# Cross-attention's SP queue reordered: context, then q, then the next sequence's K

## The chip, the cores and the metric

The kernel runs on one core of one Trainium2 chip. The metric is the device time of one execution in microseconds (us); the median of three is compared. A second figure, the span, is the part of one profiled execution from its first to its last instruction on the engines.

## The reference

One decoder layer with post-normalisation over 16 sequences of 100 tokens, width 256: a Mamba block (selective scan), cross-attention over 361 context tokens per sequence, and a mixture of 8 experts with two of them for each token. The change lies in the cross-attention:

```python
# v = k = ctx_1024 (16, 361, 256), q = x (16, 100, 256); H = 16 heads of DEPTH = 16
qh = _split_heads(q @ wq + bq)
kh = _split_heads(k @ wk + bk)
vh = _split_heads(v @ wv + bv)
logits = jnp.einsum('bhqd,bhkd->bhqk', qh, kh) / jnp.sqrt(jnp.asarray(DEPTH, jnp.float32))
logits = logits + mask * -1000000000.0
attn = jax.nn.softmax(logits, axis=-1)
out = jnp.einsum('bhqk,bhkd->bhqd', attn, vh)
out = out.transpose(0, 2, 1, 3).reshape(q.shape[0], -1, D)
return out @ wo + bo
...
x = _layernorm(x + _L0_xattn_ref(ctx_1024, ctx_1024, x, mask_1x1xSxS2_fk1, ...), axis=-1)
```

## The kernel before

The kernel has three stages, one after the other: `stage_a` (the scan block and the projections of q, to about 485 us), `stage_b` (cross-attention, to about 881 us) and `stage_c` (the experts). Only `stage_b` is touched, and in it only the program of SP, the engine that issues all of this stage's DMAs.

**The loop.** `stage_b` treats one sequence per body. `sequences` writes a `lead`, bodies 0 and 1 unrolled, a hardware loop with bodies 2 to 13 (two in each turn, `s` = 0 and 1, `s` being the half of every double buffer that the body's own sequence uses), and bodies 14 and 15 unrolled. Each body has four steps (`j` = 0 to 3) of four heads. In a step TensorE (PE) multiplies attention by V (`times_v`, `o_ps` L1454), computes the step's last two scores and the next step's first two (`scores`, L1425) and transposes probabilities (`turn`, L1438); VectorE (DVE) takes row maxima (`mask_and_max`, L1285), ScalarE (ACT) the exponentials (L1211), and both copy transposed probabilities out (L1293, L1202).

**Work for later sequences in body b.** PE computes K of sequence b+2 in two halves, "K0" in step 1 and "K1" in step 2 (`keys`, L1410, four matmuls each); for K0 it waits until the context of b+2 is in `ctxT[s]`, the buffer `early` of the trace's names. V of b+1 comes from `ctxT[1 - s]` (`values`, L1418), V1 and V2 in step 3. Behind K0 in step 1 stands the output projection of b-1 (`project`, L1473), which waits for `oT` of DVE (L1311). In step 3 PE also computes the first two scores of b+1 (`first_scores`), for which it waits for the spread K of b+1 (`k4`, `k` in the trace) and for the masked q of b+1 (`qm`). GpSimd (POOL) makes `qm` from `q4` (`q` in the trace) by two multiplications (`masked_q`, L1161), once q is loaded and the scores of body b-1 are done. `q4` is single, so q of b+1 is loaded after `masked_q` of b.

**K's way round.** ACT and DVE split K into a high and a low part in `k_sb` (L1194, L1337); SP stores them to HBM (`store_k`, four DMAs of 180.5 KB to `k_parts`), and loads them back spread over partitions (`load_k`, eight DMAs of 180.5 KB into `k4`).

**SP's order in a body before.** Wait until V2 of sequence b is computed (`misc_full`), then load the context of b+2 (361 KB); wait for `qm` of b, then load q of b+1 (four DMAs of 100 KB); load a part of the experts' weights `w1` (512 KB, first used in `stage_c`); store the halves of K of b+2 as DVE frees them; wait until all scores of body b are done (`s_full`), then until the stores have landed (`k_stored`), and load K of b+2 into `k4[s]`. SP executes these in order: what stands behind a wait is not issued before it ends. Each semaphore wait before `load_q`, `store_k` and `load_k` is marked by `alone`, an increment that keeps waits apart.

**The lead.** SP loads q of sequence 0, stores and loads K of 0, stores and loads K of 1, then stores q of the last four sequences (`end.store_q`, L252, two DMAs of 400 KB, once DVE has finished it at L211) and waits until that store has landed (`q_stored`). Then body 0 begins.

Of the kernel before, what the change touches and what calls it, by code (L numbers as in the profile page):

```python
# [895 lines left out]
HEADS = 16  # L896
# [11 lines left out]
def wait(eng, semaphore, value):  # L908

    if not isinstance(value, int) or value > 0:  # L910
        eng.wait_ge(semaphore, value)
# [5 lines left out]
def load_contexts(sp, dram, shared, ctx_loaded, b, s):  # L917

    sp.dma_start(shared.ctxT[:, s], dram["ctxT"][b].rearrange("(c p) t -> p c t", p=P)).then_inc(ctx_loaded[s], 16)
# [16 lines left out]
def stage_b(pr, x1, shared, q_parts, q_stored, k_parts, ident, lg, w1, w1_loaded, w_loaded, ctx_loaded):  # L936
# [7 lines left out]
    with ExitStack() as ctx:  # L944
# [3 lines left out]
        def sem(name):  # L948
            return pr.sem(ctx, name)
# [40 lines left out]
        s_full, s_taken, nmx_ready, p_ready = sem("s_full"), sem("s_taken"), sem("nmx_ready"), sem("p_ready")  # L990
# [67 lines left out]
        def sequences(eng, lead, body, tail):  # L1058

            lead(Seq(0, -1))  # L1060
            for s in range(2):
                body(Seq(0, s), s)
            with eng.Fori(1, SEQS // 2 - 1) as it:
                for s in range(2):
                    body(Seq(it, s), s)
            for s in range(2):
                body(Seq(SEQS // 2 - 1, s), s)
            tail(Seq(SEQS // 2, 0))
# [4 lines left out]
        def alone(eng):  # L1073

            eng.sem_inc(met[eng.engine], 1)

        STORES = DC * 2 * 16
# [9 lines left out]
        @block.sync  # L1087
        def _(sp):
            def load_q(seq, b):
                wait(sp, qm_ready, seq.count(1, 1))  # L1090
                alone(sp)
                for m, part in enumerate((0, 0, 1, 1)):
                    sp.dma_start(q4[m * PAIR:(m + 1) * PAIR].bitcast(F32),
                                 q_parts[part, :, bass.ds(b * STEPS, STEPS)].rearrange("(t r) n -> r t n", r=PAIR)
                                 ).then_inc(q_loaded, 16)

            def store_k(seq, s, name, o, before):
                seq.wait_freed(sp, f"{name}K{o}")
                alone(sp)
                if o == 0:  # L1100
                    wait(sp, k_loaded[s], before)
                for part in range(2):
                    sp.dma_start(k_parts[s, part, o * P:(o + 1) * P], k_sb[:, part, o].bitcast(F32)).then_inc(k_stored, 16)

            def load_k(s, stored):
                sp.wait_ge(k_stored, stored)
                for o in range(DC):
                    rows, pairs = slice(o * P, (o + 1) * P), slice(o * P // PAIR, (o + 1) * P // PAIR)
                    for m, part in enumerate((0, 1, 0, 1)):
                        sp.dma_start(k4[m * PAIR:(m + 1) * PAIR, s, pairs, 0:KEYS].bitcast(F32),  # L1110
                                     k_parts[s, part, rows].rearrange("(t r) k -> r t k", r=PAIR)
                                     ).then_inc(k_loaded[s], 16)

            def lead(seq):
                load_q(seq, 0)
                for s, name in enumerate(("", "next ")):
                    for o in range(DC):
                        store_k(seq, s, name, o, 0)
                    load_k(s, STORES * (s + 1))
                end.store_q(sp, QUADS - 1)  # L1120
                sp.wait_ge(q_stored, 32 * QUADS)

            def body(seq, s):

                if seq.makes(2):
                    sp.wait_ge(misc_full, Seq(seq.it, seq.s - 1).use("V2")[0] + 1)
                    load_contexts(sp, dram, shared, ctx_loaded, seq.count(1, 2), s)
                if seq.makes(1):
                    load_q(seq, seq.count(1, 1))

                expert = slice(seq.it, seq.it + 1) if isinstance(seq.it, int) else bass.ds(seq.it, 1)
                sp.dma_start(w1[:, expert, s], dram["L0_ffn_W1"][expert, s * P:(s + 1) * P].rearrange("e p f -> p e f")
                             ).then_inc(w1_loaded, 16)
                if seq.makes(2):
                    for o in range(DC):
                        store_k(seq, s, "", o, seq.it * SPREADS + SPREADS)
                    alone(sp)
                    sp.wait_ge(s_full, seq.count(HEADS, HEADS))
                    alone(sp)
                    load_k(s, seq.count(STORES, 3 * STORES))  # L1140

            sequences(sp, lead, body, lambda seq: None)
            for s in range(2):
                sp.wait_ge(ctx_loaded[s], 16 * (SEQS // 2))
                sp.wait_ge(k_loaded[s], SPREADS * (SEQS // 2))
            sp.wait_ge(q_loaded, 16 * 4 * SEQS)
# [900 lines left out]
```

## Time and profile before

| | us |
|---|---|
| median of three runs | 1238.41 |
| lowest and highest | 1237.25, 1239.38 |
| the profiled execution, its own time | 1238.37 |
| its span | 1236.7 |
| PE, DVE, ACT, POOL busy in the span | 932.8, 767.8, 541.9, 588.6 |
| bodies 1 to 13, from K0 to K0 of the next (12 of them), mean | 22.45 |

PE's clock has two levels, 1.2 and 2.4 GHz; the profile gives the granted share of the higher one, so 0.50 is the lower level throughout. In a timeline a row is one run of equal instructions: start, length, engine, line, operation, output and inputs, count, and in brackets how long the engine stood idle before and what ended that. PEld is the loading of weights, which overlaps PE. SPq rows are DMA issues: the length is the time of issuing, not that of the transfer.

### The profile page before, as it was taken

The page shows a single profiled execution, that of the slowest core. Times are in us where ns is not written, and L with a number is a line of the kernel's source. Part 1 is how long each engine was busy: PE and PEld are TensorE (multiplying, and loading weights), DVE is VectorE, ACT ScalarE, POOL GpSimd, SP SyncE. Part 2 cuts the span into 40 slices and gives each one's busy share as a digit, 9 for nine tenths or more (in the row PEclk, how much of TensorE's full clock was granted, in tenths as well). Part 3 has the DMA queues.
Part 4 walks back from the last instruction along what each step waited for, and adds up shares of the span by engine and source line. Part 5 has one row for each costly group of instructions (what it writes and reads, how often), then busy time and mean ns, then how long its engine had stood idle before and what let it go on. Part 6 is the DMA issues. An engine that isn't in the chain of part 4 may idle for free. (4 is left out here: it accounts for less than half of the span.)

```text
span 1236.7 us, 19156 instructions
## 1 busy us (share of the span) xinstructions
PE 932.8 (75%) x5658; PEld 671.5 (54%) x5659; DVE 767.8 (62%) x1517; ACT 541.9 (44%) x1400; POOL 588.6 (48%) x324
## 2 busy tenths in 40 slices
PE   6577678768867778698898998987303999999920
PEld 2233344334333434477677777776302999999920
DVE  3589979989898886377687877877410111111136
ACT  3456436643843552365555656655100332232211
POOL 0678897797879895122222322221065222232145
PEclk9699889989988888799999999999556999999975
DMA  3920220041035001757657667570462111111123
GB/s 110 344 72 26 109 93 2 18 180 41 2 132 170 1 27 55 177 135 168 164 127 180 149 157 174 138 176 33 156 212 63 35 37 35 38 38 34 34 62 106
DMA packets 94002, 124.00 MB, mean 100 GB/s; under 512 B 27652, under 2 KB 85400, under 8 KB 93832
## 3 DMA queue, kind: packets, MB, share of 16 engines
q1 hardware_dynamic: 83928, 112.35, 32.0%
q0 software_dynamic: 4096, 6.57, 1.9%
q10 hardware_dynamic: 5936, 4.57, 1.1%
q8 instruction: 19, 0.31, 0.1%
q14 instruction: 23, 0.19, 0.1%
HBM read 94.71 MB, written 28.75 MB: 100 GB/s over the span
## 5 line engine op out<-in xcount | busy, mean ns | idle before, releaser
L891 PE MATMUL y_ps<-hb,ident 128*128 128x400 f32 x512 | 224.4, 576 | 110.9 <-POOL hb L516 105.2
L508 POOL TENSOR_TENSOR hb<-w,Bs 128x1600 f32<-128x1600 f32 x64 | 230.5, 3602 | 44.0 <-DVE w L791 40.2
L891 PEld LDWEIGHTS y_ps<-hb,ident 128*128 128x128 f32 x512 | 102.2, 212 | 219.8 <-POOL hb L516 142.0
L633 ACT ACTIVATE dA<-w,decay 128x400 f32<-128x400 f32 x256 | 142.0, 587 | 158.6 <-DVE hb L765 109.0
L1211 ACT ACTIVATE prob<-prob,nmx 100x361 f32<-100x361 f32 x256 | 150.6, 589 | 120.4 <-DVE nmx L1298 120.4
L1779 ACT ACTIVATE hT<-hT_ps,b1c 128x128 f32<-128x128 f32 x256 | 69.7, 383 | 222.8 <-PE hT_ps L1962 222.8
L1285 DVE CUSTOM_DVE_ANT_0 prob<-s_ps,early 100x361 f32<-100x361 f32 x256 | 126.1, 530 | 53.0 <-PE s_ps L1425 49.4
L516 POOL TENSOR_TENSOR hb<-hb,Cs 128x800 f32<-128x800 f32 x64 | 129.5, 2024 | 61.8 <-DVE hb L757 61.8
L1161 POOL TENSOR_SCALAR qm<-q,early 128x800 fp32r<-128x800 f32 x32 | 72.7, 2284 | 157.5 <-DMA q<-q_parts 137.3
L1752 POOL COPY early<-w 128x2048 f32 x32 | 60.5, 1893 | 159.7 <-PE hT_ps L1962 159.7
L1962 PEld LDWEIGHTS hT_ps<-scratch,early 128*128 128x128 f32 x1024 | 120.8, 194 | 3.5 <-issue 1.9
L1962 PE MATMUL hT_ps<-scratch,early 128*128 128x128 f32 x1024 | 121.3, 277 | 1.3 <-DVE scratch L1898 1.3
L757 DVE TENSOR_TENSOR_SCAN dA<-dA,hb 128x800 f32<-128x800 f32 x64 | 116.2, 1815 | 7.6 <-ACT dA L633 7.6
L757 DVE TENSOR_TENSOR_SCAN hb<-dA,hb 128x800 f32<-128x800 f32 x64 | 115.9, 1811 | 5.1 <-POOL hb L508 3.8
L1971 PE MATMUL y_ps_c<-w,hT 128*128 x512 | 115.9, 379 | 0.9 <-DVE y_sb L1914 0.9
L1971 PEld LDWEIGHTS y_ps_c<-w,hT 128*128 128x128 f32 x512 | 94.8, 190 | 12.9 <-issue 1.3
L1454 PE MATMUL o_ps<-pT,v 128*32 128x100 f32 (+1 forms) x1536 | 81.2, 258 | 21.2 <-ACT pT L1202 20.1
L1898 DVE COPY scratch<-x_ps 128x256 f32<-128x256 f32 x33 | 14.0, 425 | 125.1 <-PE x_ps L1950 125.1
L1454 PEld LDWEIGHTS o_ps<-pT,v 128*32 128x32 f32 (+1 forms) x1536 | 67.5, 113 | 36.3 <-DVE pT L1293 23.0
L1425 PE MATMUL s_ps<-k,qm 128*100 128x362 f32 x256 | 80.2, 391 | 2.7 <-DVE mx L1285 2.6
L1438 PE MATMUL t_ps<-ident,prob 100*128 100x100 f32 (+1 forms) x768 | 80.4, 255 | 1.9 <-ACT prob L1211 1.9
L1438 PEld LDWEIGHTS t_ps<-ident,prob 100*128 100x128 f32 (+1 forms) x768 | 77.9, 154 | 4.2 <-ACT prob L1211 2.4
(229 smaller groups left out, 1314.8 us busy)
## 6 DMA issues: line engine op xcount, KB each, us to landing
k<-k_parts SPq DMA_DIRECT2D x128, 180.5 KB, 4.3
Bs<-bc_rows SPq DMA_DIRECT2D x16, 800.0 KB, 4.4
Cs<-bc_rows SPq DMA_DIRECT2D x16, 800.0 KB, 6.3
k_parts<-k_sb SPq DMA_DIRECT2D x64, 180.5 KB, 2.4
w<-in_L_ffn_W SPq DMA_DIRECT2D x16, 512.0 KB, 6.7
w<-in_L_ffn_W SPq DMA_DIRECT2D x8, 1024.0 KB, 12.5
q<-q_parts SPq DMA_DIRECT2D x64, 100.0 KB, 5.8
early<-in_ctxT SPq DMA_DIRECT2D x16, 361.0 KB, 6.3
```

Source lines behind the costliest of these rows:

```text
L508: pool.tensor_tensor(hb[:, V % HB_RING:V % HB_RING + 2], du[:, q % 2, half(gp)].unsqueeze(1).to_broadcast(shape), Bs[:, n:n + 2].unsqueeze ...
L516: pool.tensor_tensor(hb[:, V % HB_RING], hb[:, V % HB_RING], Cs[:, n].unsqueeze(1).to_broadcast([P, HALF, QT]), ALU.mult).then_inc(hc_pool, 1)
L633: ins = act.activation(dA[V % 2][:, i * QT:(i + 1) * QT], delta[:, q % 2, g], ACT.Exp, scale=decay[:, g, n:n + 1])
L757: dve.tensor_tensor_scan(h if by_pool(V) else decays, decays, h, 0.0, ALU.mult, ALU.add).then_inc(scan_done, 1)
L891: ins = pe.matmul(y_ps[i][:, 0:QT], ident[:], hb[:, V % HB_RING, i], start=False, stop=(n == STATES - 1))
L1211: ins = act.activation(prob[:, j % 2, h], prob[:, j % 2, h], ACT.Exp, bias=nmx[:, j % 2, h:h + 1], accum_out=rsum[:, s, HG * j + h:HG * j ...
L1285: dve.tensor_tensor_reduce(prob[:, j % 2, h], s_ps[h % 2][0:STEPS, 0:KEYS], mask[:], 1.0, -3.0e38, ALU.add, ALU.max, mx[:, j % 2, h:h + 1] ...
L1425: pe.matmul(s_ps[h % 2][0:STEPS, 0:KEYS_EVEN], qm[:, s, head], k4[:, s, head * HD // PAIR], start=True, stop=True).then_inc(s_full, 1)
L1438: ins = pe.transpose(t_ps[n][0:rows, h * STEPS:(h + 1) * STEPS], prob[:, (j + 1) % 2, h, at:at + rows], ident[0:STEPS, 0:STEPS])
L1454: ins = pe.matmul(o_ps[at + PAIR * m:at + PAIR * (m + 1), c * STEPS:(c + 1) * STEPS], v[0:rows, s, n, pair, i:i + 2].rearrange("p a r -> p ...
L1962: ins = pe.matmul(hT_ps[s][f // 4][:, (f % 4) * P:(f % 4 + 1) * P], w1_tile[:, s, c, f * P:(f + 1) * P], xTt[:, s, c], start=(c == 0), sto ...
L1971: ins = pe.matmul(y_ps[:, 0:D], hT[:, 1 - s, c], w2[:, bass.ds(e, 1), c, :].rearrange("p a d -> p (a d)"), start=(c == 0), stop=(c == FC - 1))
```

## The change

SP's program of `stage_b` gets another order. In `lead`, K of sequence 1 is stored but no longer loaded. In a body, K of b+2 is no longer loaded at the end into `k4[s]`; in its place K of b+1 is loaded into `k4[1 - s]` after the context and q, ahead of `w1`, behind a wait for the scores of body b-1. So the loads of a sequence's K stand one body later than before, and behind the context and q. The number of DMAs and their sizes stay as they are, and the other engines' programs do not change.

```diff
                 for s, name in enumerate(("", "next ")):
                     for o in range(DC):
                         store_k(seq, s, name, o, 0)
-                    load_k(s, STORES * (s + 1))
+                    if s == 0:
+                        load_k(s, STORES)
                 end.store_q(sp, QUADS - 1)
                 sp.wait_ge(q_stored, 32 * QUADS)
...
                 if seq.makes(1):
                     load_q(seq, seq.count(1, 1))
+                    wait(sp, s_full, seq.count(HEADS))
+                    alone(sp)
+                    load_k(1 - s, seq.count(STORES, 2 * STORES))
...
                 if seq.makes(2):
                     for o in range(DC):
                         store_k(seq, s, "", o, seq.it * SPREADS + SPREADS)
-                    alone(sp)
-                    sp.wait_ge(s_full, seq.count(HEADS, HEADS))
-                    alone(sp)
-                    load_k(s, seq.count(STORES, 3 * STORES))
```

SP's queue from the lead's first q load through body 0, before (L1093 q, L1103 K's stores, L1110 K's loads, L252 the last q store, L919 the context, L1132 the experts' weights):

```order
L1093 DMA q<-q_parts 32x8x100 x4
L1103 DMA k_parts<-k_sb 128x361 x4
L1110 DMA k<-k_parts 32x4x361 x8
L1103 DMA k_parts<-k_sb 128x361 x4
L1110 DMA k<-k_parts 32x4x361 x8
L252 DMA q_parts<-w 128x2x400 x2
L919 DMA early<-in_ctxT 128x2x361
L1093 DMA q<-q_parts 32x8x100 x4
L1132 DMA w<-in_L_ffn_W 128x1024
L1103 DMA k_parts<-k_sb 128x361 x4
L1110 DMA k<-k_parts 32x4x361 x8
```

The same stretch of SP's queue now:

```order
L1093 DMA q<-q_parts 32x8x100 x4
L1103 DMA k_parts<-k_sb 128x361 x4
L1110 DMA k<-k_parts 32x4x361 x8
L1103 DMA k_parts<-k_sb 128x361 x4
L252 DMA q_parts<-w 128x2x400 x2
L919 DMA early<-in_ctxT 128x2x361
L1093 DMA q<-q_parts 32x8x100 x4
L1110 DMA k<-k_parts 32x4x361 x8
L1136 DMA w<-in_L_ffn_W 128x1024
L1103 DMA k_parts<-k_sb 128x361 x4
```

The eight loads of K of sequence 1 have moved from ahead of the last q store to behind body 0's q load, and the loads at the body's end are gone (they stand in body 1).

SP's queue in the loop's second body (`s` = 1), from its last q loads to its end, before:

```order
L1093 DMA q<-q_parts 32x8x100 x2
L1132 ISA
L1132 DMA w<-in_L_ffn_W 128x1024
L1048 REGISTER_ALU
L1103 DMA k_parts<-k_sb 128x361 x2
L1048 REGISTER_ALU
L1103 DMA k_parts<-k_sb 128x361 x2
L1138 REGISTER_ALU
L1106 REGISTER_ALU
L1110 DMA k<-k_parts 32x4x361 x8
```

And now:

```order
L1093 DMA q<-q_parts 32x8x100 x2
L911 REGISTER_ALU
L1106 REGISTER_ALU
L1110 DMA k<-k_parts 32x4x361 x8
L1136 ISA
L1136 DMA w<-in_L_ffn_W 128x1024
L1048 REGISTER_ALU
L1103 DMA k_parts<-k_sb 128x361 x2
L1048 REGISTER_ALU
L1103 DMA k_parts<-k_sb 128x361 x2
```

The eight K loads stood last in a body, ahead of the next body's context; now they stand between q and `w1`, and the next context follows K's stores directly.

## Rows read from the trace of the kernel before

**Rows 1.** Windows of two bodies: span, busy us (instructions), granted clock, DMA share, GB/s.

```profile
589.10:613.00 23.90, 19.99 (x195) 16.21 (x195) 18.18 (x61) 13.91 (x45) 5.63 (x4) 1.00 0.68 163
613.00:636.50 23.50, 21.55 (x195) 17.20 (x195) 15.70 (x52) 11.45 (x37) 5.64 (x4) 0.93 0.56 137
```

**Rows 2.** Waits of 540 to 860 us: total, times, longest.

```profile
POOL qm L1161 <- DMA q<-q_parts: 106.0, 12, 9.9
...
PE misc_b L1410 <- DMA early<-in_ctxT: 9.0, 13, 2.0
```

**Rows 3.** Timeline of PE at K0 of bodies 1, 4, 6, and body 6's K1.

```profile
543.59 1.48 PE L1410 MATMUL misc_b<-early 128*128 128x361 f32 x4 [1.31 <-DMA early<-in_ctxT]
...
612.98 1.63 PE L1410 MATMUL misc_b<-early 128*128 128x361 f32 x4 [2.05 <-DMA early<-in_ctxT]
...
658.44 1.48 PE L1410 MATMUL misc_b<-early 128*128 128x361 f32 x4 [0.20 <-DMA early<-in_ctxT]
...
663.29 0.69 PE L1425 MATMUL s_ps<-k,qm 128*100 128x362 f32 x2
663.82 1.38 PE L1410 MATMUL misc_b<-early 128*128 128x361 f32 x4
```

**Rows 4.** Timeline of all engines around body 6, 648 to 671 us.

```profile
648.20 3.64 SPq L1110 DMA_DIRECT2D k<-k_parts  x8
...
652.52 0.41 SPq L919 DMA_DIRECT2D early<-in_ctxT  x1
...
653.26 1.82 SPq L1093 DMA_DIRECT2D q<-q_parts  x4
...
657.59 0.65 PE L1425 MATMUL s_ps<-k,qm 128*100 128x362 f32 x2
...
658.94 0.36 DVE L1311 TENSOR_TENSOR oT<-o_ps,inv_sb 128x200 f32<-128x200 f32 x1
...
659.75 1.02 PE L1473 MATMUL misc_b<-early,oT 128*100 128x256 f32 x4
...
660.40 4.54 POOL L1161 TENSOR_SCALAR qm<-q,early 128x800 fp32r<-128x800 f32 x2 [8.08 <-DMA q<-q_parts]
...
660.71 1.23 PE L1454 MATMUL o_ps<-pT,v 128*32 128x100 f32 x24
...
670.19 0.69 PE L1425 MATMUL s_ps<-k,qm 128*100 128x362 f32 x2
```

**Rows 5.** Timeline of PE in body 14, which has no K0.

```profile
833.83 0.65 PE L1425 MATMUL s_ps<-k,qm 128*100 128x362 f32 x2
835.51 1.11 PE L1473 MATMUL misc_b<-early,oT 128*100 128x256 f32 x4 [1.04 <-DVE oT L1311]
```

**Rows 6.** Timeline of all engines from the lead into body 1, 499 to 534 us.

```profile
499.85 2.02 SPq L1103 DMA_DIRECT2D k_parts<-k_sb  x4
...
504.84 0.63 DVE L211 SCALAR_TENSOR_TENSOR w<-t_ps,w 128x400 fp32r<-128x400 f32 x1 [0.71 <-ACT w L244]
...
505.94 3.85 SPq L1110 DMA_DIRECT2D k<-k_parts  x8
...
509.88 0.93 SPq L252 DMA_DIRECT2D q_parts<-w  x2
...
512.35 0.91 PE L1425 MATMUL s_ps<-k,qm 128*100 128x362 f32 x2
...
516.72 0.37 SPq L919 DMA_DIRECT2D early<-in_ctxT  x1
...
520.09 2.77 PE L1410 MATMUL misc_b<-early 128*128 128x361 f32 x4 [6.83 <-DMA early<-in_ctxT]
...
533.41 0.69 PE L1425 MATMUL s_ps<-k,qm 128*100 128x362 f32 x2
```

**Rows 7.** DMA issues of 640 to 800 us: KB each, median us to landing.

```profile
k<-k_parts SPq DMA_DIRECT2D x56, 180.5 KB, 4.4
...
early<-in_ctxT SPq DMA_DIRECT2D x7, 361.0 KB, 6.1
```

## The prediction

> **What bounds the kernel now.** I read the windows by body first. In cross-attention PE works 20.0 us of the 22.5 that a body takes [rows 1]; no other engine comes near it throughout. So I asked what ends PE's idle time. The waits view has one entry that a DMA order can touch: K0's matmuls wait for the context 13 times between 540 and 860 us, 9.0 us in all, the longest 2.0 [rows 2]. POOL's 106.0 us of waiting for q stand in the same view, but that is POOL's own idle time, and whether PE pays for it is a question of slack, below. The third reading is the opening: in body 0 PE stands idle for 6.83 us for the same reason [rows 6]; it lies outside the window of rows 2. K0's waits are thus 15.8 us, and the timeline tells why the context is late. In body 6 it is issued at 652.52, behind eight K loads that take SP from 648.20 to 651.84, and PE finds it landed at 658.44 [rows 3, 4].
>
> **Steady bodies: when the context comes now.** It must wait for V2 of the sequence, since V2 reads the same buffer. V2's matmuls end just ahead of the next body's first two scores, one body of 22.0 us ahead of those of 670.19 [rows 4], so at about 648.2. So the issue moves from 652.52 to about 648.4, some 4 us earlier, and nothing big is queued ahead of it. Its landing took 5.9 us here and 6.1 in the median [rows 7]; with the longest of these it lands at 654.5. PE is ready for K0 at 658.24, when the scores of 657.59 end. The cover is 3.7 us even without a faster landing. The wait goes in all 13 bodies: **9.0 us**.
>
> **Its edges.** A waited-for K0 costs more than the idle time shown. The scores ahead of K1 start at 663.29 and K1 at 663.82, 0.53 later, with the weights loaded under the scores, and K1 takes 1.38, K0 1.48 [rows 3]. K0 unblocked would start at 657.59 + 0.53 = 658.12 instead of 658.44. Next in line is the output projection, 1.31 behind K0 [rows 3, 4], so 659.43 from that side, perhaps 659.34 with the shorter K0. From the other side it waits for `oT`: body 14 has no K0, and there the projection starts 1.68 after those scores and has waited 1.04 for `oT` [rows 5]; for body 6 that means 659.27. So it starts at 659.35 to 659.45 instead of 659.75. That is 0.3 to 0.4 for a wait of 0.20: 0.1 to 0.2 beyond the wait, on which I take 0.15. The next block, `o_ps` at 660.71, follows in PE's order. Thirteen bodies give **2.0 us**; the bounds are 0, if `oT` ends up the later one by as much, and 3.4 at 0.26 each (0.16 of overlap and 0.10 of a shorter K0).
>
> **A stretch at the lower clock.** The body of 613.00 has 21.55 us of PE work where its neighbour has 19.99, the same instructions, at a granted clock of 0.93 [rows 1]. It begins with the longest wait, 2.05 us [rows 3]; after the shorter ones the clock stayed at 1.00. With the wait gone I expect the clock to hold 2.4 GHz: **1.5 us**, bounds 0 and 1.6.
>
> **Body 0.** Before: SP has K's stores out at 501.87 and finds them landed at 505.94, 4.1 us after the last issue; it issues eight loads until 509.79, then the q store until 510.81, and waits for it until 516.72, 5.9 us, as it goes behind those loads; then the context, 3.4 us from issue to PE's start at 520.09 [rows 6]. Now the q store goes as soon as DVE has finished q, at 505.47, with nothing ahead but the K stores. It is out at 506.4. For its landing I have two rows: 4.1 us (0.72 MB of stores, nothing behind them) and 5.9 us (0.8 MB behind 1.44 MB of loads). The first is the nearer case. So q is stored at 510.5, the context issued then and landed at 514.0; PE has finished the scores at 513.26. The wait shrinks from 6.83 to 0.7: **6.1 us**. With 5.9 us it would be 2.5 and the gain 4.3; with no wait left 6.8.
>
> The Trainium skill, "DMA: Bandwidth & Descriptors", section "Anatomy of one DMA", puts a DMA's fixed part at about 2 us, most of it the receipt of the last write, and the section "Where 436 GB/s comes from" names the peak rate. By these an estimate for the 0.8 MB is 2.0 + 1.8 = 3.8 us from the first issue, which would leave no wait and give 6.8 instead of 6.1. No row here shows so fast a pair of stores; the nearest took 4.1 us from its last issue, for less data, and I go by that.
>
> **What is moved behind.** The K loads lose their lead of a body. Eight issues take 3.64 us. In body 6 the context (0.65 with the step to q) and the q loads (1.82) go first, so K is issued from about 651.0 to 654.7. One landing takes 4.4 us in the median, and 6.1 is the context's with 1.44 MB ahead of it [rows 7]; K is in by 659 to 661. PE asks for it at 670.19 less the gain: 9 us of slack. In body 0 K goes out from 513.0 to 516.9, lands by 523, and PE asks at 533.41 - 6.1 = 527.3: 4 us. Neither is paid for. The store's wait for `k_stored` leaves the path too: K has been stored for 2 us or more by then. SP's new wait for the scores of body b-1 is met when it is reached, because V2, for which SP waited just before, is computed behind those scores. `w1` follows K at 654.7 and is first used in `stage_c`; the stores of K of b+2 come only after K0 is computed and split, past 660, when SP has long been free, so they are not held up.
>
> q comes 4 us earlier, and POOL starts at 655 to 656 instead of 660.40. Before, `qm` was ready at 664.94 and asked for at 670.19 [rows 4], so PE had 5 us of slack: worth **0**. It could cost a little if POOL's work now falls on DVE operations in the chain to `oT`; I give that nothing, and it is inside the bound of the edges.
>
> **The sum.** 9.0 + 2.0 + 1.5 + 6.1 = 18.6 us. PE's order behind K0 is full to the end of the body, and what waits (`o_ps` for copies of ACT, the projection for `oT`) hangs on PE's scores and moves with them. The experts begin after the last sequence, so the gain passes through. The profiled execution took 1238.37 us, its span 1236.7, and the median is 1238.41, so one sum serves both: 1238.4 - 18.6 = 1219.8.
>
> **The rivals.**
> - *The chain through DVE and ACT takes over.* For: in step 1 `oT` is nearly as late as PE already, 659.27 against 659.4. If that holds up each body so that half of the steady waits and no edges come back, the gain is 6.1 + 1.5 + 4.5 = 12.1 and the time 1226.3. Against: in steps 2 and 3 of body 6 PE shows no wait for ACT or DVE but for the router. 10%.
> - *Body 0 gains little.* The q store's landing is set by traffic already in flight, and SP waits for it all the same. With 0 to 4 us in body 0 the gain is 12.5 to 16.5: 1222 to 1226. 13%.
> - *More than the sum.* In body 0 PE works at the lower clock when K0 starts: K0 takes 2.77 us there and 1.38 at the upper level [rows 3, 6]. If the clock recovers sooner now, because PE pauses less, K0 and the block behind it save up to 2.4 us more: 1216 to 1218. 13%.
> - *Slower: K comes too late.* The mechanism is PE's wait for K ahead of the first scores in step 3. It decides from the point where the eight loads land more than 9 us later than I have them in a steady body, and to outweigh 18.6 us over 14 bodies they must be 9 + 1.3 = 10.3 us late or more; at 12.5 us the loss is 3.5 in each, 49 in all less 18.6, so 1269. For: DMA engines are busy for 0.68 of a body [rows 1], and the context, q, K and `w1` are now one block of 2.7 MB. Against: at 163 GB/s, the mean of a body, that block takes 16.6 us and K's part ends before `w1`'s, at 13.5 us, still 8 us ahead of need. 3%.
> - *The change does nothing.* The context could be held by something that the change does not touch, V2 or SP's own issuing. V2 is there 4 us before the old issue, which leaves little room. 1238. 3%.
>
> **How the numbers follow.** The forecast has the remaining 58%, at 1218 to 1222. The range should reach from the better clock to the first two rivals: 1215.5 to 1227; it leaves out the slower case, the empty one and the ends of the tails. A measurement of this kernel tells 0.2%, 2.5 us, from no change. All cases but the last two are faster by more than that: 0.94; same 0.03; slower 0.03.
>
> **What would show it.** In the trace after: no wait of K0's matmuls for the context in bodies 1 to 13, and at most 1 us in body 0; bodies of about 21.5 us instead of 22.45; the context issued right after V2; POOL's q products 4 to 5 us earlier in a body; no granted clock below 1.00 between 530 and 860 us. A wait of the scores (L1425) for K would prove me wrong at the slack, a wait of the projection for `oT` at the edges, and a body 0 whose context goes out after 513 us at the landing of the q store.

## The result and the profile after

The changed kernel takes 1224.72 us (median of four, 1224.66 to 1228.34) where the kernel before takes 1237.97 (median of four; 1238.41 were its first three). The ratio is 0.9901, 95% interval 0.9884 to 0.9919: 13.3 us faster by the medians, 10 to 14 by the interval. The forecast was 1219.8, or 18.6 us, with a range of 1215.5 to 1227. The time lies in the range but above the band of 1218 to 1222 that had the 58%, and the gain is 0.71 of what the sum gave. The profiled execution after is the slowest of its four, 1228.34 us with a span of 1226.7; outside cross-attention it is 3.1 us longer than the profiled execution before (below).

The waits of 540 to 850 us after (total, times, longest). The entry of K0 for the context, 9.0 us in 13 [rows 2], is gone; POOL's wait for q has fallen from 106.0 to 30.3; and PE's weight loads now wait in places for DVE.

```profile
POOL qm L1161 <- DMA q<-q_parts: 30.3, 12, 2.9
...
PEld misc_b L1473 <- DVE oT L1311: 5.3, 8, 1.3
...
PEld s_ps L1425 <- DVE mx L1285: 4.2, 15, 0.3
```

Windows of two bodies after (span, busy us of PE, PEld, DVE, ACT and POOL, granted clock, DMA share, GB/s), which answer to [rows 1]. The clock is 1.00 in these and at every moment from 530 to 850 us, and the DMA load is what it was.

```profile
581.92:604.21 22.29, 20.30 (x196) 16.16 (x195) 17.40 (x59) 13.09 (x43) 6.24 (x5) 1.00 0.66 163
669.96:692.01 22.05, 20.20 (x196) 16.12 (x195) 17.25 (x58) 13.05 (x43) 6.06 (x5) 1.00 0.64 162
```

The opening after, in the timelines of SP and PE, answers to [rows 6]. The q store goes out at 507.10 without K's loads ahead of it, the context at 512.64, and K0 waits 1.25 us instead of 6.83.

```profile
501.40 2.01 SPq L1103 DMA_DIRECT2D k_parts<-k_sb  x4
507.10 0.92 SPq L252 DMA_DIRECT2D q_parts<-w  x2
512.64 0.38 SPq L919 DMA_DIRECT2D early<-in_ctxT  x1
513.14 1.87 SPq L1093 DMA_DIRECT2D q<-q_parts  x4
515.12 3.70 SPq L1110 DMA_DIRECT2D k<-k_parts  x8
...
516.05 2.77 PE L1410 MATMUL misc_b<-early 128*128 128x361 f32 x4 [1.25 <-DMA early<-in_ctxT]
```

**Where the time went.** Four marks in both traces split `stage_b`: the K matmuls of the lead (497.12 before, 498.67 after), K0 of body 0, the scores ahead of K0 in bodies 1 and 13, and POOL's first instruction of `stage_c` (L1719, 881.38 and 869.90).

| stretch | before | after | difference |
|---|---|---|---|
| lead's K to body 0's K0 | 22.97 | 17.38 | -5.59 |
| to the scores ahead of K0, body 1 | 21.54 | 20.99 | -0.55 |
| twelve bodies, scores to scores | 270.40 | 264.29 | -6.11 |
| to the start of `stage_c` | 69.35 | 68.57 | -0.78 |
| sum | 384.26 | 371.23 | -13.03 |

The first 497 us are 1.55 us longer in this execution and the stretch from 881.38 or 869.90 on 1.5 us; the change touches neither. The opening gave nearly what was forecast (6.1). The steady bodies gave half (12.5 were forecast), and their part is the question.

**The stretch that did not shrink.** The operation `nmx` is DVE's negation of the row maxima of a step (100x4 elements, L1298), which ACT's exponentials of that step need. Body 6 before and body 7 after (the one nearest to it whose nmx of step 1 takes its usual 0.17 to 0.19 us), all engines, from the scores ahead of K0 to K1. Before (rows that did not stand ahead of the prediction):

```profile
657.80 0.17 DVE L1298 TENSOR_SCALAR nmx<-mx 100x4 f32<-100x4 f32 x1
...
658.01 0.60 ACT L1211 ACTIVATE prob<-prob,nmx 100x361 f32<-100x361 f32 x1 [1.75 <-DVE nmx L1298]
...
660.15 0.54 ACT L1194 ACTIVATE k_sb<-misc_b,early 128x361 fp32r<-128x361 f32 x1
...
660.72 0.59 DVE L1337 SCALAR_TENSOR_TENSOR k_sb<-misc_b,early,k_sb 128x361 fp32r<-128x361 f32 x1 [0.52 <-ACT k_sb L1194]
...
662.53 0.53 DVE L1285 CUSTOM_DVE_ANT_0 prob<-s_ps,early 100x361 f32<-100x361 f32 x1
```

After:

```profile
669.48 0.65 PE L1425 MATMUL s_ps<-k,qm 128*100 128x362 f32 x2
669.69 0.19 DVE L1298 TENSOR_SCALAR nmx<-mx 100x4 f32<-100x4 f32 x1
...
669.92 0.60 ACT L1211 ACTIVATE prob<-prob,nmx 100x361 f32<-100x361 f32 x1 [1.78 <-DVE nmx L1298]
669.96 1.38 PE L1410 MATMUL misc_b<-early 128*128 128x361 f32 x4
...
671.32 1.10 PE L1473 MATMUL misc_b<-early,oT 128*100 128x256 f32 x4
...
672.06 0.55 ACT L1194 ACTIVATE k_sb<-misc_b,early 128x361 fp32r<-128x361 f32 x1
...
672.64 0.59 DVE L1337 SCALAR_TENSOR_TENSOR k_sb<-misc_b,early,k_sb 128x361 fp32r<-128x361 f32 x1 [0.55 <-ACT k_sb L1194]
...
674.43 0.53 DVE L1285 CUSTOM_DVE_ANT_0 prob<-s_ps,early 100x361 f32<-100x361 f32 x1
...
675.03 0.86 PE L1425 MATMUL s_ps<-k,qm 128*100 128x362 f32 x2
675.73 1.38 PE L1410 MATMUL misc_b<-early 128*128 128x361 f32 x4
```

Measured from the scores: K0 starts at 0.48 instead of 0.85 and the projection at 1.84 instead of 2.16, as forecast. But ACT's copy of K stands at 2.58 (2.56 before), DVE's low part at 3.16 (3.13), the maxima of step 2 at 4.95 (4.94), and K1 at 6.25, where it was 6.23 with a wait of 0.20. ACT's copy of K stands in its queue behind three exponentials, which begin with nmx of step 1, and a copy of pT, and DVE's low part, residual and maxima stand behind that copy; PE's scores ahead of K1 need those maxima. This chain was already as late as PE. The other bodies of the kernel before say the same, by their wait for the context:

| wait of K0 before | 0.16 | 0.20 | 0.28 | 0.35 | 0.45 | 0.75 | 0.93 | 1.26 |
|---|---|---|---|---|---|---|---|---|
| scores to K1 | 6.23 | 6.23 | 6.26 | 6.32 | 6.43 | 6.72 | 6.90 | 7.24 |

Above 0.3 us the stretch is the wait plus 5.98; below it stays at 6.23 to 6.26. The exception is the body with the wait of 2.05, 9.66 us, which has the stretch at the lower clock. The floor was in the trace before the change. Over the 13 bodies the stretch sums to 88.46 us before and 82.57 after, 5.9 less. The forecast of 12.5 less amounts to 76.0. Thirteen times 6.23 is 81.0: the floor keeps 5.0 us. The remaining 1.6 us are bodies in which nmx takes longer than 0.17 us, the worst of them body 1:

```profile
534.83 4.55 POOL L1161 TENSOR_SCALAR qm<-q,early 128x800 fp32r<-128x800 f32 x2 [2.82 <-issue]
...
537.26 0.78 DVE L1298 TENSOR_SCALAR nmx<-mx 100x4 f32<-100x4 f32 x1
```

POOL's q products came earlier with q, and now run across nmx of step 1, on which the chain begins. Before the change they ran across nmx of step 2, which took 0.24 to 0.71 us in five of the bodies 1 to 13.

### The profile page after: what moved, and what is told of

It reads as the page before. It is cut to its first block and busy times, and to the rows that moved or that the text cites. A ratio compares the mean times of both kernels' runs of the same rounds, so it can differ in the third digit from the quotient of the medians.

```text
span 1226.7 us, 19137 instructions
## 1 busy us (share of the span) xinstructions
PE 940.1 (77%) x5658; PEld 673.1 (55%) x5659; DVE 766.2 (62%) x1517; ACT 540.9 (44%) x1400; POOL 589.1 (48%) x324
## 3 DMA queue, kind: packets, MB, share of 16 engines
q10 hardware_dynamic: 5936, 4.57, 1.1%
## 5 line engine op out<-in xcount | busy, mean ns | idle before, releaser
L891 PE MATMUL y_ps<-hb,ident 128*128 128x400 f32 x512 | 229.6, 587 | 106.8 <-POOL hb L516 101.2
L891 PEld LDWEIGHTS y_ps<-hb,ident 128*128 128x128 f32 x512 | 105.4, 219 | 219.5 <-POOL hb L516 139.1
L1171 POOL COPY inv_wide<-inv 100x256 f32<-100x256 f32 x16 | 6.4, 398 | 224.1 <-DVE inv L1306 224.1
L1971 PEld LDWEIGHTS y_ps_c<-w,hT 128*128 128x128 f32 x512 | 94.8, 190 | 12.9 <-issue 1.3
L1454 PE MATMUL o_ps<-pT,v 128*32 128x100 f32 (+1 forms) x1536 | 79.4, 254 | 21.5 <-ACT pT L1202 20.5
## 6 DMA issues: line engine op xcount, KB each, us to landing
w<-in_L_ffn_W SPq DMA_DIRECT2D x8, 1024.0 KB, 12.5
```

The source lines that it names most:

```text
L891: ins = pe.matmul(y_ps[i][:, 0:QT], ident[:], hb[:, V % HB_RING, i], start=False, stop=(n == STATES - 1))
L1454: ins = pe.matmul(o_ps[at + PAIR * m:at + PAIR * (m + 1), c * STEPS:(c + 1) * STEPS], v[0:rows, s, n, pair, i:i + 2].rearrange("p a r -> p ...
L1971: ins = pe.matmul(y_ps[:, 0:D], hT[:, 1 - s, c], w2[:, bass.ds(e, 1), c, :].rearrange("p a d -> p (a d)"), start=(c == 0), stop=(c == FC - 1))
```

## The experiments

Three names recur in the expectations. The chain theory says that the steady bodies are held by the chain through DVE and ACT just shown; the collision theory, that POOL's product lengthens nmx and the body with it; the order theory is the prediction's, by which PE's own order sets the body.

A table of what the traces and the timings gave stands first. "Stage" is the time from the lead's K matmuls to the first POOL instruction of `stage_c` in the profiled execution; "body" is the mean of twelve, from the scores ahead of K0 in body 1 to those in body 13. Three sets ran on different chips and times, each against its own runs of the kernel before (medians 1239.66, 1241.62 and 1242.25), which spread there from 1232 to 1251; ratios of one set are comparable: the first four experiments, the next four, and the last three.

| kernel | median us | ratio to before (interval) | stage | body |
|---|---|---|---|---|
| before | | 1 | 384.3 | 22.53 |
| changed kernel, first pair | 1224.72 | 0.9901 (0.9884 to 0.9919) | 371.2 | 22.02 |
| opening alone | 1236.63 | 0.9972 (0.9951 to 0.9994) | 384.2 | 23.24 |
| steady part alone | 1232.11 | 0.9944 (0.9923 to 0.9966) | 376.1 | 22.02 |
| K ahead of q | 1227.27 | 0.9899 (0.9876 to 0.9922) | 370.9 | 22.00 |
| K behind a store | 1269.2 | 1.0257 (1.023 to 1.0283) | 403.2 | 24.24 |
| changed kernel again | 1226.56 | 0.9876 (0.9852 to 0.99) | 373.2 | 21.99 |
| earlier copy of K | 1223.84 | 0.9861 (0.9837 to 0.9885) | 367.0 | 21.60 |
| the same in the kernel before | 1238.75 | 0.9989 (0.9963 to 1.0014) | 383.7 | 22.54 |
| q product held | 1224.81 | 0.9866 (0.9842 to 0.989) | 370.7 | 21.91 |
| copy and product | 1219.5 | 0.9815 (0.978 to 0.985) | 366.6 | 21.56 |
| context ahead of the q store's wait | 1225.31 | 0.9853 (0.9819 to 0.9886) | 369.6 | 21.98 |
| all three | 1218.97 | 0.9803 (0.977 to 0.9837) | 363.8 | 21.56 |

### The opening alone

```diff
                     for o in range(DC):
                         store_k(seq, s, name, o, 0)
-                    load_k(s, STORES * (s + 1))
+                    if s == 0:
+                        load_k(s, STORES)
...
                     load_q(seq, seq.count(1, 1))
+                if first(seq):
+                    load_k(1 - s, seq.count(STORES, 2 * STORES))
```

> Only the opening of the change: K of sequence 1 is loaded behind q in body 0, and every later body keeps the old order (K, context, q). Chain theory (the steady bodies' gain is cut by the path through ACT and DVE from nmx of step 1 to the scores ahead of K1, 6.23 us whatever PE does): body 0's wait of K0 falls from 6.83 to about 1.2 us as in the changed kernel, and this alone gives 5.5 to 6.5 us, 1231.5 to 1232.5 against 1238. Order theory of the prediction (the steady bodies give 12.5 us and the opening 6.1): the same here, 1232, so that the two differ in the run of the steady bodies alone. Rival (the opening gains nothing of its own, since the clock is at its lower level there either way): 1236 or more.

Measured: 0.9972, 3.5 us (0.7 to 6.1), less than the expected 5.5 to 6.5. In its trace K0 of body 0 does not wait at all, and the stretch up to it is 16.1 us instead of 23.0. But the stage as a whole is as long as before: the later bodies, in the old order, waited 12.9 us for the context in 12 waits, and after three of them PE's clock fell: its twelve bodies take 278.9 us where the kernel before takes 270.4. Two of the three, in PE's timeline of this kernel (lines 3 further down):

```profile
697.49 1.48 PE L1413 MATMUL misc_b<-early 128*128 128x361 f32 x4 [2.68 <-DMA early<-in_ctxT]
698.80 1.86 PE L1476 MATMUL misc_b<-early,oT 128*100 128x256 f32 x4
...
722.42 2.50 PE L1413 MATMUL misc_b<-early 128*128 128x361 f32 x4 [1.77 <-DMA early<-in_ctxT]
724.72 1.74 PE L1476 MATMUL misc_b<-early,oT 128*100 128x256 f32 x4
```

The projection takes 1.86 and 1.74 us there and 1.02 at the upper level [rows 4]. So the opening's part is real where it lies, and this one execution lost it again in bodies that keep the old order. Whether the earlier start makes the later waits worse or this was chance is open: the interval of the timing includes the expected 5.5 us, and also as little as 0.7, which would fit the rival. The trace has one more body for the floor: body 2 has the old order and no wait, and its stretch from scores to K1 is 6.23 us.

### The steady part alone

Against the kernel before:

```diff
                 if seq.makes(1):
                     load_q(seq, seq.count(1, 1))
+                    if not first(seq):
+                        wait(sp, s_full, seq.count(HEADS))
+                        alone(sp)
+                        load_k(1 - s, seq.count(STORES, 2 * STORES))
...
                         store_k(seq, s, "", o, seq.it * SPREADS + SPREADS)
-                    alone(sp)
-                    sp.wait_ge(s_full, seq.count(HEADS, HEADS))
-                    alone(sp)
-                    load_k(s, seq.count(STORES, 3 * STORES))
```

> Only the steady part: the lead loads K of sequence 1 as before, and from body 1 on K of the next sequence is loaded behind the context and q. Chain theory: K0 does not wait in bodies 1 to 13, but from the scores ahead of K0 to K1 there are still 6.23 us, and the run saves 6 to 7.5 us (1230.5 to 1232). Order theory of the prediction: 12.5 us (1225.5). With the opening's run the two savings should add to that of the change, 13.2.

Measured: 0.9944, 6.9 us (4.2 to 9.5), and a stage of 376.1 against 384.3, 8.1 less. The 12.5 us of the prediction lie outside the interval, and the 6 to 7.5 of the chain theory inside. Scores to K1 is 6.22 to 6.24 us in the seven bodies with nmx at 0.17. Part of the trace's 8.1 is body 0, whose wait was 5.29 in this execution and 6.83 before. With the opening's 3.5 the two parts add to 10.4 us by the ratios, where the whole change has 12.3 in its first pair: less, but within the intervals.

### K's loads ahead of q's

```diff
                 if seq.makes(1):
-                    load_q(seq, seq.count(1, 1))
                     wait(sp, s_full, seq.count(HEADS))
                     alone(sp)
                     load_k(1 - s, seq.count(STORES, 2 * STORES))
+                    load_q(seq, seq.count(1, 1))
```

> The changed kernel with K's loads ahead of q's: context, K, q. If the context's place alone counts, 1224.7 as the changed kernel, and POOL's q products start about where they did before the change (2.8 to 3.2 us after the scores ahead of K0), so that they no longer fall on nmx of step 1 (0.17 us throughout) but may fall on nmx of step 2. Collision theory (POOL's product beside the small DVE operation nmx of step 1 lengthens it from 0.17 to as much as 0.78 us and the body by the same): 1.0 to 1.6 us faster than the changed kernel, 1223.3 to 1223.8. If q's earlier place is worth something of its own: slower than 1224.7.

Measured: 0.9899, in its set 12.5 us (9.7 to 15.4). There is no context wait in bodies 1 to 13, so it is the context's place that removes it; q's earlier place is worth nothing that can be told. POOL's product starts 3.4 to 5.0 us after the scores, nmx of step 1 takes 0.17 us in all bodies, and scores to K1 is 6.22 to 6.24 in bodies 2 to 13, as the collision theory says. The 1.0 to 1.6 us did not come: nmx of step 2 is long instead (0.34 to 0.83 us in ten bodies), and a body takes 22.00 us. The collision moved, and its cost with it.

### K's loads behind a store

```diff
                 if seq.makes(2):
-                    for o in range(DC):
-                        store_k(seq, s, "", o, seq.it * SPREADS + SPREADS)
+                    store_k(seq, s, "", 0, seq.it * SPREADS + SPREADS)
+                if seq.makes(1):
+                    wait(sp, s_full, seq.count(HEADS))
+                    alone(sp)
+                    load_k(1 - s, seq.count(STORES, 2 * STORES))
+                if seq.makes(2):
+                    store_k(seq, s, "", 1, seq.it * SPREADS + SPREADS)
```

The loads between context and `w1` are taken out.

> The changed kernel with K's loads moved further back, behind the stores of K0's half, to find where the slower rival begins. They are issued 4.1 to 7.8 us after the scores ahead of K0, the second half's stores behind them, and PE asks for K 12.2 us after those scores. The landing of the last load in the trace of the changed kernel comes some 4.4 us after its issue: 12.2 us, at the edge. Both theories: a wait of 0 to 1 us in each body, 1224.7 to 1238. If the slack is as large as the prediction put it (9 us for loads issued at -3 us), the edge is where this run stands; no wait at all would mean more slack than that, several us in each body less.

Measured: 1.0257, by the medians 30 us slower than the kernel before, so some 44 us slower than the changed kernel, where both theories had 0 to 13. Its profiled execution is the fastest of its eight (1256.64), and its stage is 32 us longer than that of the changed kernel. SP and PE at one of its bodies (lines 2 further down in the lower part):

```profile
687.67 3.67 SPq L1110 DMA_DIRECT2D k<-k_parts  x8
...
697.32 0.57 PE L1427 MATMUL s_ps<-k,qm 128*100 128x362 f32 x2 [1.62 <-DMA k<-k_parts]
```

The last load lands 6.0 us after its issue (687.67 + 3.67 to 697.32), not 4.4, the median of all eight in [rows 7], and PE waited 1.62 us there. In the 13 bodies PE waited 23.2 us for K, at most 2.59, and bodies take 23.3 to 25.6 us. Of the rest of the 32 us three stretches at the lower clock are a part (601 to 605, 649 to 656 and 844 to 847 us); the remainder was not taken apart. In the changed kernel the loads of this body position are issued 5.8 to 2.2 us ahead of the scores ahead of K0; with 6.0 us for the landing they are in 3.8 us after them, 8.8 us before they are asked for at 12.6 (657.59 to 670.19 in [rows 4]). This run, 10.7 us later, is 1.9 us past the edge, near the wait of 1.62. So the slower rival has its mechanism, and the changed kernel is some 8.8 us from it. Its own trace says the same: in bodies 1 to 13 the last load of K lands 3.3 to 5.0 us after the scores, 7.6 to 9.3 us before PE asks.

### The changed kernel again

> The changed kernel once more, beside the kernels of this set: 1224.7, and in its trace a body of 22.0 us, 6.23 us from the scores ahead of K0 to K1 where nmx of step 1 takes 0.17 us, and longer by as much as that operation is longer.

Measured: 1226.56, ratio 0.9876. In bodies 2 to 13 scores to K1 follows nmx of step 1: 6.22 to 6.24 where it takes 0.17 us, 6.32 at 0.26, 6.38 at 0.32, 6.42 at 0.36, 6.74 at 0.67. Behind body 13 this execution takes 71.4 us where the first takes 68.6. There, in the first step of body 14, nmx took 0.68 us beside POOL's product, PE paused 1.65 us, and the clock was at its lower level from 821.0 to 824.4.

### ACT's copy of K earlier, in the changed kernel

```diff
-                    if h == HG - 1 and 1 <= j <= DC and seq.makes(2):
+                    if h == HG - 2 and 1 <= j <= DC and seq.makes(2):
                         copy_k(seq, "", j - 1, seq.count(STORES, 2 * STORES))
```

> The changed kernel with ACT's copy of K moved ahead of the third exponential of steps 1 and 2 (it stood ahead of the fourth): 0.78 us earlier on the chain that leads through ACT's copy, DVE's low part, the residual and the maxima to the scores ahead of K1. Chain theory: K1 comes 0.4 to 0.5 us earlier in each of 13 bodies, until PE's own work (5.7 to 5.8 us) is the limit: 4 to 6 us less than the changed kernel, 1219 to 1221. If PE's own order sets the body's length: no change, 1224.7. If ACT is the limit (the copy now stands ahead of an exponential that PE's transposition waits for): slower.

Measured: in the trace, a body of 21.60 instead of 21.99 us, 4.7 us over twelve. Body 4 of it, whose nmx takes 0.17:

```profile
602.27 0.64 PE L1425 MATMUL s_ps<-k,qm 128*100 128x362 f32 x2
...
604.29 0.56 ACT L1194 ACTIVATE k_sb<-misc_b,early 128x361 fp32r<-128x361 f32 x1
604.89 0.59 DVE L1337 SCALAR_TENSOR_TENSOR k_sb<-misc_b,early,k_sb 128x361 fp32r<-128x361 f32 x1
...
606.84 0.53 DVE L1285 CUSTOM_DVE_ANT_0 prob<-s_ps,early 100x361 f32<-100x361 f32 x1 [0.23 <-PE s_ps L1425]
...
607.65 0.65 PE L1425 MATMUL s_ps<-k,qm 128*100 128x362 f32 x2
```

The copy stands 2.02 us after the scores instead of 2.56, and now DVE waits for PE's scores (0.23) and not the reverse: K1 starts at 5.86. That is the chain theory's forecast in the trace. In the timing the gain over the changed kernel of the same set is 2.7 us of medians, less than the 4 to 6 expected, and the two ratios' intervals overlap.

### The same copy in the kernel before

> The same move of ACT's copy of K in the kernel before. Chain theory: there K0 comes late with its context, ACT would find it not yet computed at the earlier place, and waits; where the wait for the context was 0.2 to 0.5 us the chain gives at most 0.2 us a body, 0 to 2 us in all: 1236 to 1238. If the move helps by itself, whatever the context does: as much as in the changed kernel, 4 to 6 us.

Measured: 0.9989, no change that can be told, and a body of 22.54. K0's waits are still 0.2 to 2.2 us. The edit works only when the context is early: in body 12, the one of bodies 1 to 13 without a wait, scores to K1 is 5.86; in the others it is 6.19 to 6.46 and in two 9.84 and 9.55, where the waits of 2.24 and 1.94 us brought the lower clock. The two limits, the context and ACT's copy, are in parallel, and taking either alone leaves the other.

### POOL's product held, in the changed kernel

```diff
-            def masked_q(seq, s):
+            def masked_q(seq, s, hold=False):
...
                 alone(pool)
+                if hold:
+                    pool.wait_ge(nmx_ready, seq.count(SPS, 2))
+                    alone(pool)
                 for i in range(PAIR // HD):
...
-                    masked_q(seq, 1 - s)
+                    masked_q(seq, 1 - s, True)
```

> The changed kernel with POOL's q product held back until nmx of step 1 is done. Collision theory: nmx takes 0.17 us in every body, and the excess of 0.54, 0.18, 0.25, 0.13, 0.20 us and smaller ones goes, 1.6 us in all: 1223.1. POOL's 4.55 us then end 5.0 us after the scores, ahead of nmx of step 2 at 6.1 and 7 us ahead of need. If the longer nmx was chance or DMA traffic: 1224.7.

Measured: the nmx operations of the changed kernel and of this one (duration in ns, least, median and most):

```profile
L1298 DVE TENSOR_SCALAR nmx<-mx x51: 169/170/783, 537.3 to 812.8; 100x4 f32<-100x4 f32 x51
```

```profile
L1301 DVE TENSOR_SCALAR nmx<-mx x51: 170/171/172, 540.4 to 814.3; 100x4 f32<-100x4 f32 x51
```

All 51 take 0.17 us, and scores to K1 is 6.22 to 6.24 in bodies 2 to 13. So the long ones were POOL's doing. A body takes 21.91 us, 1.0 to 1.4 us less over twelve. The timing (0.9866 against 0.9876) cannot tell that.

### Both, the context ahead of the wait, and all three

The first of these joins the last two edits. The second:

```diff
                 end.store_q(sp, QUADS - 1)
-                sp.wait_ge(q_stored, 32 * QUADS)
...
+                if first(seq):
+                    sp.wait_ge(q_stored, 32 * QUADS)
+                    alone(sp)
                 if seq.makes(1):
                     load_q(seq, seq.count(1, 1))
```

> The changed kernel with both cures: ACT's copy of K ahead of the third exponential, and POOL's q product held until nmx of step 1. The first took the stretch from the scores ahead of K0 to K1 from 6.23 to about 5.87 us, the second took away the bodies in which it was longer because nmx took 0.2 to 0.8 us. Chain and collision theory: K1 5.86 us after the scores in every body, bodies of 21.5 to 21.6 us, 4.5 us less than the changed kernel from body 1 to 13. If the two overlap (the longer nmx is hidden once the copy comes earlier): as with the earlier copy alone, 21.6 to 21.7 us a body.

> The changed kernel with body 0's context issued ahead of the wait for the q store, which it does not need. The wait of K0 in body 0 (1.25 us in the changed kernel's trace, 0.54 to 1.41 in the others of its order) goes: 0.5 to 1.4 us faster. If the q store lands later for having the context beside it, q of sequence 1 comes later, but PE asks for it 14 us after: no loss. No theory here gives more than 1.4 us, unless the shorter pause lets PE's clock recover sooner in body 0 (K0 takes 2.77 us there, 1.38 at the upper level): then 1 to 2 us more.

> All three together: the earlier copy of K, the held q product, and the context ahead of the wait for the q store. If the parts add: the changed kernel less 4.5 to 5 us in bodies 1 to 13 and less 0.5 to 1.4 us in body 0, about 1219 where the changed kernel takes 1224.7. If PE's own work is now the limit everywhere, as the chain theory has it, no wait of PE is left in steps 1 and 2 but the 0.2 us or so of the projection for oT.

Measured: with both, 0.9815, a body of 21.56 us and K1 at 5.77 to 5.93 throughout. The context ahead of the wait takes away the rest of body 0's wait and lets the clock rise during K0: K0 takes 2.02 us instead of 2.77 (2.42 in the run of all three), and the stretch to it 16.0 us instead of 17.4 and 16.7. From the lead's K to the scores of body 1 it is 2.5 and 2.0 us shorter than in the two traces of the changed kernel, as expected. Its timing, 0.9853 (0.9819 to 0.9886), can't be told from the changed kernel's. All three: 0.9803 (0.977 to 0.9837) and 1218.97 us; its stage is 363.8 against 371.2 and 373.2. That the median meets the expected 1219 is in part luck: the kernel before was 4 us slower in this set than in the first pair. In step 1 PE now works without a gap:

```profile
621.74 0.65 PE L1430 MATMUL s_ps<-k,qm 128*100 128x362 f32 x2
622.22 1.38 PE L1415 MATMUL misc_b<-early 128*128 128x361 f32 x4
623.58 1.10 PE L1478 MATMUL misc_b<-early,oT 128*100 128x256 f32 x4
624.61 1.23 PE L1459 MATMUL o_ps<-pT,v 128*32 128x100 f32 x24
625.77 0.57 PE L1430 MATMUL s_ps<-k,qm 128*100 128x362 f32 x2
```

Its bodies of 21.56 us are what the prediction had computed (about 21.5), reached with two more edits than the change has. It beats both kernels: by its ratio 24 us less than before (20 to 29), where the changed kernel's ratios give 12 and 15, and 6.3 us less by the medians than the kernel that has the change and the earlier context only.

## Why the prediction was right or wrong

- **The time** lies in the range and above the forecast band. The range reaches that far for the sake of the first two rivals, and the first of them (half of the steady waits and no edges, 1226.3) is nearer to what happened than the sum. The second covers the number (1222 to 1226) but not the cause: body 0 gained nearly all that was forecast.
- **The sign, the cause and the cover** were right. The context is issued right after V2 (660.93 in the body shown, 8.5 us before its scores) and no K0 of bodies 1 to 13 waits. The cover is larger than the forecast 3.7 us, as a context lands 3.4 us after its issue in the median of 640 to 800 us, not 6.1.
- **Body 0, 6.1 us**: measured 5.59 in the first pair, and 6.3 in the changed kernel's second trace (22.97 against 16.67). The old opening took 22.25 to 22.97 us in three traces. The landing of the q store was taken as 4.1 us after the last issue; it was 4.6 (508.02 to 512.64). The row chosen was the nearer one of the two. The estimate of 3.8 us from the first issue, worked out from the Trainium skill, "DMA: Bandwidth & Descriptors", section "Anatomy of one DMA", is not borne out: it took 5.5 (507.10 to 512.64). That section's fit is for DMAs that GpSimd issues, and these come from SP.
- **The clock, 1.5 us**: right for this pair. In three traces of the old order (before, the opening alone, the earlier copy in the kernel before) the lower clock followed all six waits of 1.77 us and more in bodies 1 to 13, at 1.6 to 1.7 us beyond the wait in five and 2.8 in the sixth, and none of those up to 1.50. The number of such bodies differs from run to run (one, three, two), which would fit the spread of the old order's times; that was not shown.
- **The wait, 9.0 us, and its edges, 2.0**: here a term was too large, by the step "PE's order behind K0 is full to the end of the body, and what waits ... hangs on PE's scores and moves with them". It held for the projection and the block behind it (1.84 and 2.87 after the scores, forecast 1.8 to 1.9). It did not hold at the scores ahead of K1, which need DVE's maxima, and those were fixed by the chain from nmx of step 1 through ACT's three exponentials and its copy of K. Of waits shorter than 0.25 us nothing comes back and of longer ones all but 0.25: 5.0 us less than the sum had. The first rival named a chain through DVE and ACT, but looked at `oT` for it, where there was 0.1 us of room; its 10% was too little, since the floor could be read off the bodies with short waits.
- **POOL's earlier product, 0**: the text saw that it could fall on DVE operations in the chain and gave it nothing. It cost 1.6 us in the first trace, 1.1 in the second. POOL also started 5.5 us or more earlier in a body, not 4 to 5.
- **K's slack, 9 us**: measured 7.6 to 9.3. The working was right, but "lose their lead of a body" was not: in the steady bodies the old place at a body's end and the new one behind the next body's q are only some 3.5 us apart (issued 9.4 and 5.8 us ahead of the scores ahead of K0), though they stand in two bodies of the program. K of sequence 1 moved most, from 505.94 to 515.12.
- **The total**: 18.6 less 5.0, 1.6 and 0.5 (body 0) is 11.5 us, and 0.6 and 0.8 came from the rest of body 0 and behind body 13: 12.9 against the 13.0 of the traces. These 1.4 us were not forecast and are not all the change's: behind body 13 the changed kernel's second trace is 2.1 us longer than the kernel before.

## What to carry to other kernels

When a wait of varying length recurs in a loop, plot the length of the stretch around it against the wait before summing the waits: where the stretch stops shrinking, another chain is as late, and only the part above that point comes back. When a transfer is made earlier, follow the engine that it releases: its work moves in time and can fall on a short operation of another engine that stands at the head of a chain. And try the next limit's cure together with the change: alone, in the kernel before, the earlier copy was worth nothing.

## What the runs showed that was not expected

- A DVE operation of 100x4 elements in SBUF, nmx, 0.17 us alone, takes longer while POOL multiplies 128x800 elements in SBUF. In the thirteen traces it took 0.169 to 0.172 us all 689 times without POOL's product beside it, and more than 0.18 us 74 of the 143 times with it. Where it starts decides: 70 of the 74 end 0.95, 2.31, 3.21 or 4.57 us (within 0.01) after the product's start, whose two multiplications start 2.26 us apart. One that starts 2.3 to 3.03 us after the product's start is held until 3.21, and all that started 3.04 to 3.67 after it took 0.17. So q's place of some tenths of a microsecond decides whether a body pays. The longest took 1.44 us and stood in the first step of body 14 of the run with the context ahead of the wait; PE's clock fell behind it (rows below). The maxima, which read PSUM (0.53 us), show no such change. The Trainium skill, "GPSIMD Engine Reference", section "Specifications", names contention on the SBUF interfaces that GpSimd and VectorE share, for VectorE instructions in a 2-port perf mode or with two SBUF inputs. The trace agrees that the two get in each other's way; nmx has one SBUF input, and no run here shows in which mode it ran.

```profile
814.90 4.54 POOL L1163 TENSOR_SCALAR qm<-q,early 128x800 fp32r<-128x800 f32 x2
...
815.77 1.44 DVE L1300 TENSOR_SCALAR nmx<-mx 100x4 f32<-100x4 f32 x1
...
819.03 1.40 PE L1456 MATMUL o_ps<-pT,v 128*32 128x100 f32 x24 [2.41 <-ACT pT L1204]
```

- In the old order's three traces a context wait of PE of 1.77 to 2.81 us in bodies 1 to 13 was followed by matmuls at the lower level in six of six cases, and one of up to 1.50 us in none. Five of them cost 1.6 to 1.7 us on top, the one of 2.81 us, in body 1 of the opening's run, 2.8. The other runs show that the length of the pause does not decide alone. In the run with K behind a store the clock fell behind pauses of 1.97, 2.17 and 2.18 us, but not behind 2.59 (row below) and 1.78. In the changed kernel's second trace it fell behind one of 1.65.

```profile
574.72 0.57 PE L1427 MATMUL s_ps<-k,qm 128*100 128x362 f32 x2 [2.59 <-DMA k<-k_parts]
```
